# Spreading eleven zero fills over the tiles of an attention, and moving one group's statistics and root

## The edit

The fill of slot rows number n (n from 1 on) is issued once the attention's result of tile n-1 is added to `h`; the first fill goes out when it did, and the loads of `wo` and `bo` follow the last one. In round -1, VectorE takes the third group's statistics ahead of its share of the values of tile 0, and ScalarE takes the root of that group ahead of its share of those values; the normalising of the group stays where it was.

```diff
             pool.wait_ge(t_mm, NT)
-            for lo in range(0, SLOTS, FILL_ROWS):
+            for n, lo in enumerate(range(0, SLOTS, FILL_ROWS)):
+                if n:
+                    pool.wait_ge(A[0]["out"], n)
                 pool.dma_start(slots_dram[lo:lo + FILL_ROWS, :].rearrange("(p r) n -> p (r n)", r=6), zero[:, :]
                                ).then_inc(s_zfill, 16)
             pool.dma_start(wo[:, :, :], a1_wo).then_inc(s_wo, 16)
@@ ScalarE, attention0
                 for g in range(-1, NT):
                     if g == 0:
-                        root(6, GROUPS[2])
                         normalised(GROUPS[2], 3)
@@
                     if g < NT - 2:
                         take_qk(g + 2, 1)
+                    if g < 0:
+                        root(6, GROUPS[2])
                     if g < NT - 1:
                         take_v(g + 1)
                         for i in range(ng):
@@ VectorE, attention0
-                    if g < NT - 1:
-                        take_v(g + 1)
                     if g < 0:
                         tile_statistics(GROUPS[2])
                         normalise_group(GROUPS[2], 6)
+                    if g < NT - 1:
+                        take_v(g + 1)
```

## The computation

```python
h = tok_ref(x, ...)                                     # (32, 36, 192)
h = h + attn0(layernorm(h), Wq, bq, Wk, bk, Wv, bv)     # 12 heads of 16
h = h + ffn0(layernorm(h), gate_w, shared_*, wg, wu, wd)  # 16 experts, top 2
h = h + attn1(layernorm(h), w_q, w_k, w_v, w_o, b_o)    # 12 heads of 64
h = h + ffn1(layernorm(h), router_w, Wg, Wu, Wd)        # 8 experts, top 2

def attn0(x):                                           # scores within one image
    q, k, v = (x @ Wq.T + bq) / 4, x @ Wk.T + bk, x @ Wv.T + bv
    probs = softmax(q @ k.T * mask)
    return probs @ v
```

## Where the time went without the edit

| what | value |
|---|---|
| median of 3 runs | 808.32 us (807.76 to 809.4) |
| the profiled execution | 812.01 us, span 810.2 us |
| TensorE busy | 677.2 us, 84% of the span |
| VectorE / ScalarE / GpSimd busy | 481.8 / 338.5 / 147.9 us |
| TensorE clock, mean granted | 0.891 |
| DMA over the span | 81.26 MB, mean 100 GB/s |

### One profiled run, no edit

The page is one execution under the profiler, slowest core; times in us unless marked ns, Lnnn a source line. Parts: engine busy times, 40 slices in busy tenths (PEclk is TensorE's granted clock), DMA queues, the critical chain, the costliest instruction groups (busy, mean ns, idle before and its releaser), DMA issues. The chain is left out here.

```text
span 810.2 us, 20264 instructions
## 1 busy us (share of the span) xinstructions
PE 677.2 (84%) x8001; PEld 569.5 (70%) x8001; DVE 481.8 (59%) x1102; ACT 338.5 (42%) x668; POOL 147.9 (18%) x159
## 2 busy tenths in 40 slices
PE   3997699858897899999988848999997615999992
PEld 1697589855566899999956636888886514576772
DVE  2588478764634455545414475877784574777760
ACT  1253656541123454445411123554553212777761
POOL 3203000000470000000055000000000007086854
PEclk9999699956799999999999967999998555999997
DMA  7765400030323688888531000000000135476723
GB/s 168 206 179 221 166 2 4 3 89 1 89 60 108 189 232 228 227 235 232 165 90 53 1 0 2 10 6 11 11 10 6 49 89 142 122 179 159 169 32 69
DMA packets 38367, 81.26 MB, mean 100 GB/s; under 512 B 7767, under 2 KB 19279, under 8 KB 38278
## 3 DMA queue, kind: packets, MB, share of 16 engines
q1 hardware_dynamic: 29046, 65.19, 28.8%
q0 software_dynamic: 9248, 15.03, 7.2%
HBM read 65.75 MB, written 15.32 MB: 100 GB/s over the span
## 5 line engine op out<-in xcount | busy, mean ns | idle before, releaser
L1655 DVE SCALAR_TENSOR_TENSOR shared<-wraw,shared 128x768 f16<-128x768 f32 x75 | 71.4, 955 | 12.9 <-ACT shared L1222 11.9
L1222 ACT ACTIVATE shared<-wraw 128x768 f16<-128x768 f32 x75 | 62.6, 837 | 17.4 <-DMA wraw<-e_wa 16.9
L1062 PE MATMUL ps<-wd,hb 128*96 128x192 f32 x384 | 66.2, 329 | 0.7 <-ACT ysb L1399 0.7
L1062 PEld LDWEIGHTS ps<-wd,hb 128*96 128x96 f32 x384 | 61.1, 163 | 3.4 <-issue 3.4
L600 POOL DMA_INDIRECT big<-slots,slot_i x22 | 21.8, 989 | 177.1 <-SPq L542 170.7
L1364 ACT ACTIVATE silu<-ps 128x432 f32<-128x432 f32 (+1 forms) x36 | 17.9, 501 | 86.2 <-PE ps L413 81.7
L1004 PE MATMUL ps<-wd,big 128*108 128x192 f32 x264 | 44.4, 328 | 8.4 <-DVE big L1995 8.4
L638 POOL DMA_INDIRECT slots<-work,tok_out x24 | 43.5, 1812 | 38.8 <-issue 24.4
L1004 PEld LDWEIGHTS ps<-wd,big 128*108 128x108 f32 x264 | 42.5, 173 | 11.1 <-DVE big L1995 11.1
L591 POOL DMA_INDIRECT slots<-xn,slot_i x22 | 23.8, 1081 | 141.0 <-DVE slot_i L1922 134.6
L614 POOL COPY tok_in<-tok_of 108x3 uint32<-108x3 uint32 (+1 forms) x9 | 6.5, 723 | 228.0 <-DVE tok_of L1963 228.0
(11 more groups left out here) (304 smaller groups left out, 2221.2 us busy)
## 6 DMA issues: line engine op xcount, KB each, us to landing
wraw<-e_wa SPq DMA_DIRECT2D x48, 288.0 KB, 3.4
wd<-e_wd SPq DMA_DIRECT2D x24, 576.0 KB, 5.8
wraw<-e_wa SPq DMA_DIRECT2D x48, 192.0 KB, 3.7
slots<-zero POOLq DMA_DIRECT2D x11, 576.0 KB, 9.4
wraw<-e_wa SPq DMA_DIRECT2D x48, 96.0 KB, 3.3
big<-w SPq DMA_DIRECT2D x4, 907.5 KB
shared<-xcol SPq DMA_DIRECT2D x7, 408.4 KB
xg<-slots SPq DMA_DIRECT2D x16, 144.0 KB, 5.3
```

The costliest lines, as they stand in the source:

```text
L1062: mm = nc.tensor.matmul(ps[:BT[l], 7, j * D:(j + 1) * D], hb[:, s, o:o + BT[l]], wd[:, s, q, :], start=q == 0, stop=q == HC - 1)
L1222: nc.scalar.mul(wah[s][:, p, :], wraw[:, p, :], W_SCALE).then_inc(B[l]["wh"], 1)
L1655: nc.vector.scalar_tensor_tensor(out=wal[s][:, p, :], in0=wraw[:, p, :], scalar=W_SCALE, in1=wah[s][:, p, :], op0=ALU.mult, op1=ALU.subtra ...
```

## On the chip

The edit saved 1.0% of the run time.

| | kernel before | changed kernel |
|---|---|---|
| median | 808.86 us (807.76 to 811.06, 4 runs) | 800.89 us (799.64 to 801.97, 4 runs) |
| ratio | | 0.9898, 95% interval 0.9869 to 0.9926 |
| profiled execution, span | 810.2 us | 797.8 us |
| TensorE clock, mean granted | 0.891 | 0.901 |

The spans of the two profiles differ by 12.4 us. Of that, 2.6 us lie ahead of the first fill (issued at 69.19 us before, at 66.61 us after), where nothing is changed, and 1.4 us behind the scatter of the first experts (599.33 and 597.88 us to the end), where nothing is changed either.

The account below looks back on a forecast made before the run. The prediction took the first attention's start to run on latency between TensorE's scores and ScalarE's exponentials. Terms -2.4 - 1.9 + 0.2 + 0.5 = -3.6 us, kept to the end, gave 804.7 us, range 802.2 to 808.0.

Parts of the forecast that it names:

- The stop of 2.44 us: TensorE's stop mid-run of matmuls in the first attention: an instruction fetch behind the fills, gone once they are spread, -2.4 us.
- Both table loads go: ScalarE's root moved ahead of the first exponentials uses the loaded table; two 1.28 us loads go, -1.3 and some -0.6 us.
- the scores of tiles 1 and 2: TensorE's two scores in the first attention, 9.99 us apart before, were to stand about 8 apart.
- The 0.6 us in the maxima of tile 1: First table load, with the root behind it, delays tile 1's maxima; its removal was to give some -0.6 us.
- ScalarE's root may delay the first values by 0.2 us: At the first attention's start, the moved root may hold up the first values, +0.2 us.
- +0.5 us for fetches caught behind a later fill: Ten later fills each take the DMA engines about 2 us; allowance of +0.5 us for a fetch caught behind one.
- The feared outcome: Stop unrelated to fills; ten fills beside dense attention each delay a fetch 0.5 us: 811.5 us; slower by over 0.2%: 0.07.

## Looking back

### Why the gain was twice the forecast

The kernel became 8.0 us faster (808.86 to 800.89 us; measured again on another chip 801.84 us, ratio 0.9922). The main cause is that the eleven zero fills no longer hold the DMA engines for 20 us while TensorE's instructions have to be loaded: with the fills alone spread the kernel took 803.96 us (ratio 0.9929; 805.71 us and 0.9968 on another chip), and with the ten later fills issued in one go at another place it took 808.37 us, no better than before. The smaller cause is the root's table loads: with statistics and root alone moved the kernel took 807.07 us (ratio 0.9975). Both are made larger by TensorE's clock.

The prediction had the direction and both mechanisms right. What failed is its sum: it priced the stop by its own 2.44 us, where 3.7 us went, and the two table loads at 1.9 us, where 3.0 us went, and it had no term for TensorE's clock, which cost 1.65 us at tile 2 and 1.55 us at tile 4 and slowed the matmuls behind the stop. Between the issue of the first fill and the first scatter the two profiles differ by 8.37 us, made up so:

| stretch | before | changed | difference |
|---|---|---|---|
| first fill to the maxima of tile 0 on ScalarE | 10.60 | 9.51 | -1.09 |
| from there to the values of tile 0 | 5.55 | 2.87 | -2.68 |
| values of tile 0 to tile 1 | 9.99 | 9.92 | -0.07 |
| tile 1 to tile 2 | 9.45 | 6.52 | -2.93 |
| tile 2 to tile 3 | 6.53 | 6.52 | -0.01 |
| tile 3 to tile 4 | 9.48 | 7.93 | -1.55 |
| tile 4 to the first scatter | 90.08 | 90.04 | -0.04 |

**"The stop of 2.44 us in TensorE is an instruction fetch behind the fills, and goes": right, and too small.** The stop came back when the fills were put together elsewhere (3.11 and 0.53 us, during and right behind them), was there in all three profiles with the eleven fills at the old place, each time after the same ninth matmul (2.44, 2.56 and 0.33 us, the last with a second stop of 1.50 us in the next round), and is missing in both profiles of the changed kernel. The instruction queue ties it to a fetch. Each of these six stops ends 2.3 to 2.6 us after a packet of that queue starts: 2.28 us in the kernel before (packet at 80.81 us, end of the stop at 83.09 us) and in its second profile, 2.57 and 2.28 us with statistics and root alone moved, 2.43 us for both stops with ten fills in one go later. And in the kernel before this packet comes late: it is the third packet of the execution there as in the changed kernel, but behind the first float32 matmuls on the newly normalised tokens (`ps<-cst,xn`) it starts after 6.3 us where it was 0.4 us. The packet at this place came 6.3, 6.5 and 3.9 us behind those matmuls in the three profiles with eleven fills, and between 0.1 us ahead of them and 2.6 us behind them in all seven with one fill there. This fits the Trainium skill, page "Runtime: NRT & Kernel Launch", section "Instruction fetch mechanics": the sequencer loads its instructions in blocks through a DMA queue of its own. The page calls the cost mostly hidden; with the fills' queue at 88% of the engines it was not. That the stop is TensorE waiting for its instructions is inferred from this, as no row names the engine that a packet is for. The term was mis-sized by what comes behind the stop. From the maxima to the values of tile 0 it was 5.55 us before and 1.83 us with the fills alone spread, 3.7 us and not 2.4. After the stop the clock was at its lower level (0.50 from 82 to 90 us), and the rest of the matmuls ran at half speed.

The further 1.1 us ahead of the maxima is the clock as well. The attention begins with 36 matmuls for queries and keys, which start 0.05 us apart at the upper level and 0.09 us apart at the lower one. They took 3.12 us in the kernel before, with a granted clock of 0.52, and 2.01 us in the changed one, with 0.70. At the upper spacing stood 0, 1 and 9 of their 35 steps in the three profiles with eleven fills, 26 and 20 in the changed kernel, 34 in the first profile with the fills alone spread, but only 4 in the kernel with one fill there and ten later, which had 10.42 us in that stretch. So it cannot be put down to the fills, and why the fall comes earlier or later stays open; this part of the gain was not foreseen and may be luck.

**"Both table loads go, worth 1.3 us before tile 2's scores and 0.6 us in the maxima of tile 1": the loads go, the sizes do not hold.** Tiles 1 and 2 are 2.93 us closer, in every profile with the root moved (6.52 to 6.53 us) against every one with the root at its old place and no added matmuls (9.45 to 9.48 us). The load is 1.28 us of it. The other 1.65 us is the clock: with the load left and TensorE kept busy in the wait, the distance was 7.82 us. The Trainium skill, page "ScalarE: Activation LUTs", section "What ACT_TABLE_LOAD costs", gives 1283 ns for the load, as here, and 1380 ns more for a drain at each switch. The trace does not bear out the drain: the exponential starts 0.02 us after the load ends (95.68 + 1.28 = 96.96, start 96.98 us) and what the distance has beyond the load goes when the clock alone is held up. The prediction had the scores of tiles 1 and 2 come from 9.99 to about 8 us apart; they stood 8.51 us apart. The 0.6 us in the maxima of tile 1 was hardly gained between the values of tiles 0 and 1 (9.99 to 9.92 us): the clock was low for some 7 us of that round. Where it was low for some 3.5 us and TensorE did not stop, in the kernel with ten fills in one go later, the distance was 9.06 us.

**"ScalarE's root may delay the first values by 0.2 us": too small.** The root waits 2.17 us for VectorE's statistics, and the values stand behind it. From the maxima to the values it took 2.87 us, against 1.83 us with the root at its old place: 1.04 us of loss. The 0.2 us is the root's own length, and leaves out how late VectorE's chain delivers.

**"The clock" was missing from the sum.** The prediction forecast the waits and not what TensorE does after them. In both profiles of the kernel before the clock falls three times between the maxima of tile 0 and the values of tile 4; two of these falls are gone, worth 1.65 us at tile 2 and 1.55 us at tile 4. The one at tile 4 follows a wait of 1.4 us for the context, which is there before and after. It fell with either half of the change alone (9.48 and 10.67 us between tiles 3 and 4) and not with both (7.93 and 7.92 us), so the wait alone does not decide it. The Trainium skill, page "TensorE: Matmul & The Clock Gate", section "What's actually happening", describes a gate that goes by how busy the array was of late; the trace agrees in kind, as eight added matmuls in each wait kept the clock up. What stays open is how far this counts in the whole: the kernel with the added matmuls gained 2.6 us or more between fill and scatter in its profiles (133.50 and 134.25 against 136.84 and 136.08 us) and nothing that stands clear of the spread of the runs in its times (804.59 and 805.06 against 803.96 and 805.71 us).

**"+0.5 us for fetches caught behind a later fill": nothing of it in the changed kernel.** One fill per tile holds the DMA engines for under 2 us, and from tile 4 to the scatter the way is as long as before (90.04 and 90.08 us). The mechanism is real, though: of the other four profiles with one fill per tile two have such stops, one of 0.64 us in the second profile with the fills alone spread and two of 0.33 us in the first with the added matmuls, and each ends 2.4 to 2.8 us after a packet of the instruction queue that stands in a single fill or right behind it. The feared outcome, 811.5 us with the fills disturbing the dense attention, came near only with ten fills in one go: that kernel took 808.37 us.

The sum forecast -2.4 - 1.9 + 0.2 + 0.5 = -3.6 us. In its terms the profiles show: the stop and what came behind it -3.7, ahead of the maxima -1.1, tiles 0 to 2 -3.0 (1.65 of it clock), the root before the values +1.0, the clock at tile 4 -1.55, later fetches 0; together -8.35 us.

### What to carry to other kernels

A stop of TensorE inside a run of matmuls on operands at hand, with nothing the profile can name, is worth comparing with the DMA queues of the same microseconds, the instruction queue above all: bulk transfers that nobody waits for can still hold up the instructions. Giving them out one at a time, tied to the progress of the work, cost nothing that these profiles show beyond stops of up to 0.64 us in two of six. When a stop or a wait of TensorE is priced, read the granted clock in the stretch behind it and add what the slower matmuls cost; here a wait of 1.4 us was worth about 3 us. Moving an operation that needs another table next to the last one of its kind saves both loads, but look at when its input is ready, since whatever stands behind it in the same engine's order waits too.

### What the runs showed of the hardware that was not expected

- Eleven fills of 576 KB in a row stopped TensorE for 2.44 us before tile 0's values; ten in a row beside a dense attention stopped it for 3.11 and 0.53 us. Ten fills one by one, about 3 to 9 us apart, did not stop it in four of six profiles, and for 0.64 and twice 0.33 us in the other two.
- Every one of the nine stops of 0.3 us and more with nothing to wait for, in ten profiles, ended 2.3 to 2.8 us after a packet of the instruction queue started.
- A wait of 1.4 us of TensorE was followed by a fall of the clock to 1.2 GHz in some kernels and not in others, always the same in both profiles of one kernel, at a cost of 1.55 to 1.65 us.
- A switch of ScalarE's table took 1.28 us and left no further gap ahead of the next activation.
